# Projection ahead of a value product, and a weight split behind the normalised rows

**Trace summary.** The page is one execution under the profiler, slowest core; times in us unless marked ns, Lnnn a source line. Parts: engine busy times, 40 slices in busy tenths (PEclk is TensorE's granted clock), DMA queues, the critical chain, the costliest instruction groups (busy, mean ns, idle before and its releaser), DMA issues. The chain is left out here.

```text
span 660.3 us, 15436 instructions; the slowest of 8 cores (655.6 to 660.3 us)
## 1 busy us (share of the span) xinstructions
PE 606.0 (92%) x5582; PEld 360.3 (55%) x5582; DVE 457.2 (69%) x1084; ACT 457.9 (69%) x1302; POOL 292.8 (44%) x437
## 2 busy tenths in 40 slices
PE   5679999999999978789999999999999999999777
PEld 3434332452222245357777767777777777777535
DVE  3478999889788664567666767665767676675456
ACT  2379999899999954366666757574757667667334
POOL 2102215234545400346556564748576768644204
PEclk9899999999999999989999999999999999999879
DMA  6325840000000000100000001000000000000000
GB/s 109 84 63 128 257 97 7 1 2 2 1 1 1 1 1 1 37 1 1 2 1 1 2 1 34 2 2 1 2 1 6 17 22 2 1 2 2 1 1 17
DMA packets 25729, 15.21 MB, mean 23 GB/s; under 512 B 14387, under 2 KB 23477, under 8 KB 25526
## 3 DMA queue, kind: packets, MB, share of 16 engines
q1 hardware_dynamic: 25654, 14.22, 8.7%
HBM read 10.67 MB, written 0.26 MB: 17 GB/s over the span
## 5 line engine op out<-in xcount | busy, mean ns | idle before, releaser
L791 ACT ACTIVATE a_e<-a_score,a_neg_max 128x256 f32<-128x256 f32 (+1 forms) x416 | 189.9, 625 | 17.1 <-DVE a_neg_max L886 16.9
L1677 DVE TENSOR_SCALAR_CACHE_REDUCE a_e<-a_score,mask_fill 128x577 f32<-128x577 f32 (+1 forms) x128 | 131.7, 1047 | 46.6 <-PE a_score L1460 46.6
L886 DVE TENSOR_REDUCE a_neg_max<-a_score 128x2 f32<-128x512 f32 (+1 forms) x208 | 136.8, 683 | 35.2 <-PE a_score L688 34.0
L1621 POOL TENSOR_SCALAR a_e<-a_e,a_recip 128x1601 f32<-128x1601 f32 x64 | 102.1, 1606 | 125.2 <-DVE a_recip L1689 125.2
L791 ACT ACTIVATION_READ_ACCUMULATOR a_e<-a_score,a_neg_max 128x1 f32 (+1 forms) x416 | 132.8, 358 | 0.0
L1524 ACT ACTIVATE a_eT<-a_bank 128x512 f32<-128x512 f32 (+1 forms) x160 | 77.7, 534 | 44.3 <-PE a_bank L1425 44.2
L1531 ACT ACTIVATE a_e<-a_e,a_least 128x1601 f32<-128x1601 f32 x64 | 103.7, 1622 | 1.6 <-DVE a_least L1684 1.6
L1425 PE MATMUL a_bank<-ident,a_e 128*128 128x128 f32 (+1 forms) x832 | 99.6, 276 | 3.1 <-POOL a_e L1621 3.0
L1437 PE MATMUL a_bank<-a_eT,v 128*64 128x128 f32 (+1 forms) x1664 | 98.0, 275 | 0.7 <-DVE a_eT L1653 0.7
L1437 PEld LDWEIGHTS a_bank<-a_eT,v 128*64 128x64 f32 (+1 forms) x1664 | 90.2, 137 | 13.8 <-issue 12.7
L1425 PEld LDWEIGHTS a_bank<-ident,a_e 128*128 128x128 f32 (+1 forms) x832 | 89.6, 140 | 7.5 <-issue 3.6
(11 more groups left out here) (219 smaller groups left out, 667.7 us busy)
## 6 DMA issues: line engine op xcount, KB each, us to landing
a_k_op<-a_k_parts SPq DMA_DIRECT2D x28, 100.1 KB, 2.2
a_mask_i<-in_mask_BxSxS_ik SPq DMA_DIRECT2D x2, 1089.0 KB, 9.5
a_mask_i<-in_mask_BxSxS_ik SPq DMA_DIRECT2D x2, 512.0 KB, 7.0
a_ctx_rows<-in_ctx SPq DMA_DIRECT2D x2, 512.0 KB
a_wkv_in<-in_L_xattn_Wkv SPq DMA_DIRECT2D x1, 1024.0 KB
a_ctx_rows<-in_ctx SPq DMA_DIRECT2D x2, 256.0 KB, 3.9
a_wq_in<-in_L_xattn_Wq SPq DMA_DIRECT2D x1, 512.0 KB
a_w_e_in<-in_L_ffn_ew SPq DMA_DIRECT2D x1, 512.0 KB
```

Source lines behind the costliest of these rows:

```text
L791: ex = nc.scalar.activation(e[n % SLOTS][0:r, i, :], score[w % SCORES][0:r, i % 2, :], ACT.Exp, bias=neg_max[n % SLOTS][0:r, i:i + 1], acc ...
L886: nc.vector.tensor_reduce(neg_max[n % SLOTS][0:r, w % 2 * 2:w % 2 * 2 + 2], score[w % SCORES][0:r, :, :], AX.X, ALU.max, negate=True).then ...
L1621: nc.gpsimd.tensor_scalar(x, x, recip[u % SLOTS][:, 0:1], 1.0, ALU.mult, ALU.mult).then_inc(s_norm, 1)
L1677: nc.vector.tensor_scalar(e[u % SLOTS][:, w], taken(i, half), sh.mask_fill[:, b * QT + q:b * QT + q + 1], None, ALU.add, ALU.min, accum_ou ...
```

**Old kernel.**

- time, median of 3 runs: 660.5 us (660.23 to 661.15)
- profiled execution, its own time: 662.06 us
- its span on the slowest core (core 3): 660.3 us
- spans of the 8 cores: 655.6 to 660.3 us
- TensorE busy: 606.0 us, 92%
- VectorE busy: 457.2 us, 69%
- ScalarE busy: 457.9 us, 69%
- GpSimd busy: 292.8 us, 44%

**Task.**

```python
x = x + _L1_xattn_ref(_layernorm(x), ctx_1024, mask, Wq, Wkv, Wout, bout)
x = x + _L1_ffn_ref(_layernorm(x), Wr, Wg, Wu, Wd, Sg, Su, Sd)

# _L1_xattn_ref: 16 heads of 64
dots = jnp.einsum('bhnd,bhmd->bhnm', q, k) * SCALE      # and the mask
attn = jax.nn.softmax(dots, axis=-1)
out = jnp.einsum('bhnm,bhmd->bhnd', attn, v)
return out.transpose(0, 2, 1, 3).reshape(b, n, h * d) @ Wout + bout

# _L1_ffn_ref: 16 experts of width 64, the best 2 of each row, and a shared one of width 128
shared = jax.nn.silu(xf @ Sg) * (xf @ Su) @ Sd
topk_p, topk_i = jax.lax.top_k(jax.nn.softmax(xf @ Wr, axis=-1), 2)
y = jax.nn.silu(xf @ wg) * (xf @ wu) @ wd               # for each expert, weighted by cw
```

**Change tried.** In step 32 the projection of the first seven pairs of heads is issued ahead of value product 30 and of the transposes of unit 31, no longer behind them. In the last stage GpSimd waits until the four tiles of the layer norm are normalised before it splits the down weights. Nothing else is changed.

```diff
--- before.py
+++ after.py
@@ -1277,8 +1277,8 @@
         v, k, other = ([j for j in extra[s] if j[0] in kind] for kind in ("v", "k", "qy"))
         if s == UNITS + 1:
             return pv + [("project", HP - 1, HP)]
-        end = [("project", 0, HP - 1)] if s == UNITS else []
-        return [*half[0], *pv, *v, *k, *other, *half[1], *first, *second, *end]
+        most = [("project", 0, HP - 1)] if s == UNITS else []
+        return [*half[0], *most, *pv, *v, *k, *other, *half[1], *first, *second]
 
     steps = [step(s) for s in range(STEPS)]
     lead_in = [("v", 0, 0, V_EARLY), ("v", 0, 0, V_EARLY + 1), ("q", 0, 0), ("v", 0, 0, V_EARLY + 2)]
@@ -1782,6 +1782,7 @@
         @block.gpsimd
         def _(pool):
 
+            pool.wait_ge(ln.s_xn, TT)
             nc.gpsimd.tensor_scalar(w_d[0][:, :, :], sh.w_d[:, :, :], 1.0, 1.0, ALU.mult, ALU.mult).then_inc(s_wd, 1)
             pool.wait_ge(s_wd, 1)
             nc.gpsimd.tensor_tensor(w_d[1][:, :, :], sh.w_d[:, :, :], w_d[0][:, :, :], ALU.subtract).then_inc(s_wd, 1)
```

**Estimate beforehand.** The prediction took VectorE's row normalisation to bound the last stage's start, and copy waits to hold TensorE near value products 30 and 31. Gains of 0.2 + 1.7 = 1.9 us gave 658.6 us, range 657.3 to 660.3.

**Outcome.** Run time stayed within half a per cent, down by 0.35%.

| | before | after |
|---|---|---|
| time, median of 8 runs each | 660.63 us (659.64 to 661.15) | 658.69 us (656.92 to 659.4) |
| ratio of the times, 95% interval | | 0.9965 (0.9951 to 0.9979) |
| profiled execution, its own time | 662.06 us | 658.92 us |
| its span on the slowest core | 660.3 us (core 3) | 657.1 us (core 7) |
| spans of the 8 cores | 655.6 to 660.3 us | 652.4 to 657.1 us |

What follows compares the result with a forecast made beforehand.

Steps and rivals of the forecast that it cites:

- main cause: Start of the last stage: with GpSimd's split behind the four normalised tiles, VectorE has them ready about 2.2 us earlier.
- both terms of its sum: 0.2 us at the projection between value products 30 and 31, and 1.7 us at the start of the last stage.
- The rival that the forecast feared: Last stage: VectorE's low half held until the moved split ends, ready at 628.2 as before; with a longer hole, 660.8 us.
- TensorE can't take all of it: Last stage: six warming matmuls limit the first transpose's gain to 1.3 us; up to 2.1 with earlier full clock; 1.7 taken.
- the hole only moves: End of attention: projection fills TensorE's 0.72 us wait before value product 30; nearly the same hole opens before 31; 0.2 gained.

**Why the prediction was right.**

It forecast 658.6 us, between 657.3 and 660.3; measured were 658.69, and 2.3 us (1.4 to 3.2) by the ratio. Its main cause was the right one: GpSimd's split no longer holds VectorE's normalisation, and that alone gave 1.65 us. That the forecast came within 0.1 us of the median is luck: both terms of its sum, 0.2 and 1.7 us, were too small for their stretches, which became 0.41 and 2.3 us shorter, and the eight times lie between 656.92 and 659.4.

**The main cause: GpSimd's split held VectorE's normalisation at the beginning of the last stage.** The forecast read it from two VectorE operations, the 128x4 one that adds the constant to the variances and the first of the four normalised tiles, which ended just as GpSimd's two passes did. With GpSimd's wait put in alone the 128x4 operation fell from 0.76 to 0.17 us, the four tiles from 2.79 to 1.12, and the kernel became 1.65 us faster (1.0 to 2.4); with the projection's move alone both operations stayed as long as before and the time within its uncertainty (ratio 1.0003, 0.9991 to 1.0014). It is the long GpSimd instruction that holds, not the work as such: the same split, begun as early as before but cut into nine pieces for each pass, left VectorE at 0.18 and 1.14 us and made the kernel 1.9 us faster, not told apart from the wait. The Trainium skill says what holds on its page "SBUF — State Buffer", section "Who interferes with whom": VectorE and GpSimd share a pair of ports as an exclusive lock, held for the whole instruction. By that section a VectorE operation in a two-port mode, or with two inputs in SBUF beside a GpSimd instruction that reads SBUF, blocks until the other ends if it comes second. The traces agree for the whole passes (0.76 against 0.17 us, 2.02 against 0.34 for the first tile), though no run here shows in which mode these operations ran. For the pieces they don't show a hold over a whole instruction: tiles that began 0.02 to 0.03 us behind a piece recorded at 0.30 us took at most 0.01 us longer than alone. Why is open.

**The rival that the forecast feared: the low half of the rows, held by the moved split.** It didn't come. That operation reads PSUM and one fp16 tile in SBUF; it took 0.69 us before, and 0.69 us after, beside the split's second pass of 2.37 us. The same section says that an operation with at most one SBUF input, outside the two-port modes, does not contend; this row agrees.

**"TensorE can't take all of it": right in kind, sized too small.** The forecast gave the last stage's beginning 1.7 us: 1.3 because six warming matmuls, which only keep TensorE busy, would hold the first transpose, and 0.4 for an earlier full clock. The stage's beginning, from VectorE's aggregation of the layer norm's statistics to its first ranking operation on the logits, fell by 2.3 us (8.93 on the mean of two executions to 6.66). The 1.3 came from one core on which the six matmuls took 2.41 us; after the change they took 1.46 to 2.54 us by core, and the first transpose moved from 3.73 to a mean of 1.96 us behind the aggregation, 1.8 us. The other 0.5 us lie between the first transpose and the ranking, 5.19 us on the mean before and 4.71 after, and go with TensorE's clock: cores that kept the full clock there took 4.60 or 4.61 us, before and after. The forecast looked for them in the four warming matmuls behind the transposes, which did not get shorter (1.39 us on the mean before, 1.47 after). They came behind those, in the gate and up products. On core 7 before, TensorE did nothing for 2.28 us between the warming matmuls and the transposes, and three gate matmuls behind them took 1.70 us:

```profile
621.54 1.46 PE L105 MATMUL f_ybank<-w_gu 128*128 128x512 f16 x6 [2.32 <-PEq L2057]
625.28 1.10 PE L165 MATMUL ln_turned<-ident,ln_xn 128*128 128x128 f32 x4 [2.28 <-DVE ln_xn L148]
...
627.13 1.70 PE L1814 MATMUL f_gbank<-ln_x,w_gu 128*128 128x512 f16 x3
```

After, that gap is gone and the same three took 0.81 us on that core. With only two warming matmuls in the changed kernel a gap came back (0.88 us), the products took 1.49 us, and the stage's beginning grew from 6.66 to 7.64 us on the mean. The gap alone doesn't settle it: of seven cores with that gap of 2.28 us, in four executions with GpSimd's split begun at once, three fell to the lower clock ahead of the ranking and four kept the full one.

**The projection: right that the hole only moves, unproven in the time.** The forecast said that the wait of 0.72 us ahead of value product 30 would be filled and would open again, at nearly the same size, ahead of the last value product; it did, with the same 0.72 us. The 0.2 us that it counted were 0.41 on every core: the last transposes no longer wait 0.20 us for GpSimd's normalised weights, and take 3.09 instead of 3.25 us since both halves are ready. With the projection's move alone the time of the kernel didn't fall, but its interval, from 0.6 us faster to 0.9 slower, holds 0.41 us as well as nothing. Nor does the whole change (2.3 us) stand clear of the wait alone (1.65). Whether the 0.41 us are given back behind the ranking, where a core takes 24.2 or 26.2 us by TensorE's clock, two executions of each kernel couldn't tell.

**What to carry to other kernels.**

When a small VectorE operation has several times its usual duration, look for a GpSimd instruction that ends at the same moment: a short chain of dependent VectorE operations that GpSimd can hold should not begin beside one long GpSimd instruction. Either GpSimd waits until the chain is through, or its instruction is cut into short pieces; here the two were not told apart. An engine freed earlier is worth what the next engine can take, and an idle gap closed on TensorE can give something back by the clock as well: 0.5 of the 2.3 us in this stage.

**What the runs showed of the hardware.**

Here cutting a GpSimd instruction freed VectorE almost wholly, though GpSimd never stopped: nine pieces in 2.39 us beside four tiles that took 1.14 us together, 0.02 more than alone. That holds for pieces of 128x128 of the first pass, with the tiles in step with them; no run had another timing.

What looks like the same hold stands in another place, before the change and after it (timeline after, core 7): two-input VectorE operations of the ranking on 128x64, usually 0.23 us, beside GpSimd's low half of the first hidden tile:

```profile
631.76 0.23 DVE L1950 TENSOR_TENSOR f_mark<-f_left,f_best 128x64 f32<-128x64 f32 x1
631.95 1.15 POOL L1793 TENSOR_TENSOR f_hid<-f_gated,f_hid 128x512 f16<-128x512 f32 x1 [4.89 <-ACT f_hid L1896]
632.02 1.16 DVE L1952 TENSOR_TENSOR f_mark<-f_mark,order 128x64 f32<-128x64 f32 x1
```

The second VectorE operation started 0.07 us after GpSimd began and ended 0.08 us after GpSimd did: 0.93 us more than usual. No run took this one away.

And the clock behind the beginning of the ranking is worth nearly as much as the whole change. The same window on cores 4 and 7 of the changed kernel (columns: window, its length, busy time and count of TensorE's matmuls, its weight loads, VectorE, ScalarE and GpSimd, then TensorE's granted clock, and DMA, which is idle):

```profile
634.40:638.50 4.10, 3.49 (x27) 1.94 (x28) 2.41 (x7) 1.17 (x3) 0.00 (x0) 0.97 0.00 0
```

```profile
634.40:638.50 4.10, 4.06 (x19) 2.19 (x19) 0.67 (x4) 0.60 (x1) 0.00 (x0) 0.50 0.00 0
```

Core 4 has 0.97 of the full clock, close to the level of 2.4 GHz, core 7 has 0.50, which is 1.2 GHz. From the first ranking operation to the first sum with the residual core 4 took 24.4 us and core 7 26.2. In all eight profiled executions the slowest core was one of those at 26.2 us, so in them the time was set by a core that fell to the lower clock there.
